# Norm stages reordered by halves, and the next stage's first loads, splits and router products placed inside them

## What was changed

In the norm, the inverse root is spread with transposes instead of matmuls against the identity, squares are taken per block of features and half, TensorE puts the first half's spread between the second half's sums, VectorE scales the first half before it inverts the second, and a first activation with the root function stands at the norm's start. The norm takes three new arguments: what SyncE, GpSimd and TensorE do inside its block for the stage behind it. The expert layers pass their first two chunk loads, the router's and the other small loads (now issued by SyncE instead of ScalarE), the memsets and the split of chunk 0, and the router's products. The projections and the layer 3 attention pass their first loads and the splits of their first 2 or 4 chunks (now all on GpSimd), and a fill with ones. Layer 1's feed-forward part loses two small blocks: the gains are loaded inside a norm, and the sum with the normed input is done inside the projection. The norm in front of layer 2's attention (n2a) and the one inside layer 3's attention (l3a_ln) get the new order alone.

```diff
-def norm(nc, core, name, src, center, eps, dst=None, gain=None, split=True, shift=None):
-
-
+def norm(nc, core, name, src, center, eps, dst=None, gain=None, split=True, shift=None, sync=None, gpsimd=None,
+         tensor=None):
 
 
     dst = core.xn if dst is None else dst
@@ -113,63 +112,91 @@
         mean_ready, xc_ready, sq_ready, var_ready, std_ready = map(sem, ("mean", "xc", "sq", "var", "std"))
         rstd_ready, spread, xn_ready, hi_ready, lo_ready, scaled = map(
             sem, ("rstd", "spread", "xn", "hi", "lo", "scaled"))
+        root_loaded = sem("root_loaded")
         sq = sb("sq", [P, DC, T])
         std = sb("std", [P, TB])
         rstd = sb("rstdv", [P, TB])
+        root = sb("root", [P, 1])
         xc = sb("xc_b", [P, DC, T]) if center else src
         block = ctx.enter_context(nc.Block())
         HB = TB // NH
 
+        if sync is not None:
+            @block.sync
+            def _(sp):
+                sync(sp)
+
         @block.tensor
         def _(pe):
+            def sum_squares(t):
+                for c in range(DC):
+                    mm = pe.matmul(core.bank[2 + t // HB][:, t % HB:t % HB + 1], sq[:, c, t * P:(t + 1) * P],
+                                   core.mean_w[:, 0:1], start=c == 0, stop=c == DC - 1)
+                return mm
+
+            def spread_inverse(h):
+                pe.wait_ge(rstd_ready, h + 1)
+                for b in range(HB):
+                    t = h * HB + b
+                    mm = pe.transpose(core.bank[4 + h][:, b * P:(b + 1) * P], rstd[:, t:t + 1].to_broadcast([P, P]),
+                                      core.ident[:, :])
+                mm.then_inc(spread, 1)
+
             if center:
                 for h in range(NH):
                     for c in range(DC):
                         mm = pe.matmul(core.bank[h][:, :], core.mean_w[:, :], src[:, c, half(h)],
                                        start=c == 0, stop=c == DC - 1)
                     mm.then_inc(mean_ready, 1)
-
-            for h in range(NH):
-                pe.wait_ge(sq_ready, h + 1)
-                for b in range(HB):
-                    t = h * HB + b
-                    for c in range(DC):
-                        mm = pe.matmul(core.bank[2 + h][:, b:b + 1], sq[:, c, t * P:(t + 1) * P],
-                                       core.mean_w[:, 0:1], start=c == 0, stop=c == DC - 1)
-                mm.then_inc(var_ready, 1)
-
-            for h in range(NH):
-                pe.wait_ge(rstd_ready, h + 1)
-                for b in range(HB):
-                    t = h * HB + b
-                    mm = pe.matmul(core.bank[4 + h][:, b * P:(b + 1) * P], rstd[:, t:t + 1].to_broadcast([P, P]),
-                                   core.ident[:, :], start=True, stop=True)
-                mm.then_inc(spread, 1)
+            pe.wait_ge(sq_ready, DC)
+            for t in range(HB):
+                mm = sum_squares(t)
+            mm.then_inc(var_ready, 1)
+            pe.wait_ge(sq_ready, 2 * DC)
+            sum_squares(HB)
+            sum_squares(HB + 1)
+            spread_inverse(0)
+            sum_squares(HB + 2)
+            sum_squares(HB + 3).then_inc(var_ready, 1)
+            spread_inverse(1)
+            if tensor is not None:
+                tensor(pe, xn_ready)
 
         @block.vector
         def _(dve):
+            def invert(h):
+                dve.wait_ge(std_ready, h + 1)
+                bl = slice(h * HB, (h + 1) * HB)
+                dve.reciprocal(rstd[:, bl], std[:, bl]).then_inc(rstd_ready, 1)
+
+            def scale(h):
+                dve.wait_ge(spread, h + 1)
+                if center:
+                    dve.wait_ge(xc_ready, DC * (h + 1))
+                for c in range(DC):
+                    dve.tensor_tensor(dst[:, c, half(h)], xc[:, c, half(h)], core.bank[4 + h][:, :],
+                                      ALU.mult).then_inc(xn_ready, 1)
+
             if center:
                 for h in range(NH):
                     dve.wait_ge(mean_ready, h + 1)
                     for c in range(DC):
                         dve.tensor_tensor(xc[:, c, half(h)], src[:, c, half(h)], core.bank[h][:, :],
                                           ALU.subtract).then_inc(xc_ready, 1)
-            for h in range(NH):
-                dve.wait_ge(std_ready, h + 1)
-                bl = slice(h * HB, (h + 1) * HB)
-                dve.reciprocal(rstd[:, bl], std[:, bl]).then_inc(rstd_ready, 1)
-            for h in range(NH):
-                dve.wait_ge(spread, h + 1)
-                if center:
-                    dve.wait_ge(xc_ready, DC * (h + 1))
+            invert(0)
+            scale(0)
+            invert(1)
+            if shift is not None:
+                dve.wait_ge(xn_ready, DC)
                 for c in range(DC):
-                    dve.tensor_tensor(dst[:, c, half(h)], xc[:, c, half(h)], core.bank[4 + h][:, :],
-                                      ALU.mult).then_inc(xn_ready, 1)
-                if shift is not None:
-                    dve.wait_ge(xn_ready, DC * (h + 1))
-                    for c in range(DC):
-                        dve.tensor_scalar(dst[:, c, half(h)], dst[:, c, half(h)], gain[:, c:c + 1],
-                                          shift[:, c:c + 1], ALU.mult, ALU.add).then_inc(scaled, 1)
+                    dve.tensor_scalar(dst[:, c, half(0)], dst[:, c, half(0)], gain[:, c:c + 1],
+                                      shift[:, c:c + 1], ALU.mult, ALU.add).then_inc(scaled, 1)
+            scale(1)
+            if shift is not None:
+                dve.wait_ge(xn_ready, 2 * DC)
+                for c in range(DC):
+                    dve.tensor_scalar(dst[:, c, half(1)], dst[:, c, half(1)], gain[:, c:c + 1],
+                                      shift[:, c:c + 1], ALU.mult, ALU.add).then_inc(scaled, 1)
             if split and gain is None:
                 for h in range(NH):
                     dve.wait_ge(hi_ready, DC * (h + 1))
@@ -185,6 +212,8 @@
 
         @block.gpsimd
         def _(pool):
+            if gpsimd is not None:
+                gpsimd(pool)
             if split and gain is None:
                 for h in range(NH):
                     pool.wait_ge(hi_ready, DC * h + 1)
@@ -193,10 +222,12 @@
 
         @block.scalar
         def _(act):
-            for h in range(NH):
+            act.activation(root[:, :], eps[:, :], ACT.Sqrt).then_inc(root_loaded, 1)
+            for n in range(DC * NH):
+                h, c = n // DC, n % DC
                 if center:
-                    act.wait_ge(xc_ready, DC * (h + 1))
-                act.activation(sq[:, :, half(h)], xc[:, :, half(h)], ACT.Square).then_inc(sq_ready, 1)
+                    act.wait_ge(xc_ready, n + 1)
+                act.activation(sq[:, c, half(h)], xc[:, c, half(h)], ACT.Square).then_inc(sq_ready, 1)
             for h in range(NH):
                 act.wait_ge(var_ready, h + 1)
...
+        def load(sp, c, slot):
+            sp.dma_start(raw[:, slot, :], w_dram[c]).then_inc(w_in[slot], 16)
+
+        def split_weights(pool, c, i, slot):
+            pool.wait_ge(w_in[slot], i * 16 + 16)
+            core.pool_copy(pool, wh[:, slot, :], raw[:, slot, 0:B]).then_inc(w_split, 1)
+            pool.tensor_copy(bias[:, slot, :], raw[:, slot, B:B + 2]).then_inc(w_split, 1)
+            pool.wait_ge(w_split, c * 3 + 2)
+            pool.tensor_tensor(wl[:, slot, :], raw[:, slot, 0:B], wh[:, slot, :].bitcast(F32),
+                               ALU.subtract).then_inc(w_split, 1)
+            pool.wait_ge(w_split, c * 3 + 3)
+            pool.sem_inc(raw_free, 1)
+
+        def first_loads(sp):
+            load(sp, 0, 0)
+            if routed:
+                sp.dma_start(gw[:, :, :], gate_w).then_inc(gate_in, 16)
+            load(sp, 1, 1)
+            if routed:
+                sp.dma_start(sel_raw[:, :], sel_w).then_inc(sel_in, 16)
+                if bias_row is not None:
+                    sp.dma_start(br[:, :], bias_row.partition_broadcast(P)).then_inc(bias_in, 16)
+                if b2_dram is not None:
+                    sp.dma_start(b2[:, :], b2_dram).then_inc(b2_in, 16)
+
+        def first_split(pool):
+            if routed:
+                pool.memset(parts[:, :, :], 0.0).then_inc(made, 1)
+                pool.wait_ge(made, 1)
+                pool.memset(parts[:, :, 96:97], 1.0).then_inc(made, 1)
+            split_weights(pool, 0, 0, 0)
+
+        def router(pe, normed):
+            pe.wait_ge(gate_in, 16)
+            for t in range(TB):
+                if t % (TB // NH) == 0:
+                    pe.wait_ge(normed, DC * (t // (TB // NH) + 1))
+                for c in range(DC):
+                    mm = pe.matmul(logits[:, t, :], core.xn[:, c, t * P:(t + 1) * P], gw[:, c, :],
+                                   start=c == 0, stop=c == DC - 1)
+            mm.then_inc(logits_ready, 1)
+
+        if routed:
+            before(sync=first_loads, gpsimd=first_split, tensor=router)
```

(219 more changed lines are left out.)

4 lines of the change are left out of this document (1 added, 3 removed).

## The program it belongs to

```python
def _layernorm(x, axis=-1, eps=1e-05):
    m = jnp.mean(x, axis=axis, keepdims=True)
    v = jnp.var(x, axis=axis, keepdims=True)
    return (x - m) / jnp.sqrt(v + eps)

def _rmsnorm(x, w):
    v = jnp.mean(x * x, axis=-1, keepdims=True)
    return x * jax.lax.rsqrt(v + EPS) * w

# layer 3, feed-forward (layers 0 and 2: softmax scores, other counts)
logits = x @ gate_weight.T
scores = jax.nn.sigmoid(logits)
...
cw = (jax.nn.one_hot(sel, NUM_EXPERTS, dtype=x.dtype) * w[..., None]).sum(1)
...
y = jax.nn.silu(x @ g.T) * (x @ u.T) @ d.T      # for each expert, we = its column of cw
acc = acc + we[:, None] * y
```

## Where the time went without the edit

| | |
|---|---|
| time, median of 3 runs | 2912.28 us (2910.21 to 2912.98) |
| the profiled execution's own time | 2908.62 us |
| its span in the trace | 2906.9 us |
| mean granted clock of TensorE | 0.914 |
| TensorE busy | 2564.2 us (88%) |
| VectorE busy | 1621.6 us (56%) |
| GpSimd busy | 1273.2 us (44%) |
| ScalarE busy | 1264.1 us (43%) |
| DMA | 82.18 MB, mean 28 GB/s |

### One profiled run, no edit

One profiled execution on the slowest core, in us unless ns is written; L12 is line 12 of the kernel. 1 busy time (PEld: TensorE's weight loads), 2 busy tenths in 40 slices (PEclk: granted clock), 3 DMA queues, 4 the chain that ended last, 5 costly groups with the idle time before them and its releaser, 6 DMA issues. The chain is left out here.

```text
span 2906.9 us, 41109 instructions
## 1 busy us (share of the span) xinstructions
PE 2564.2 (88%) x14578; PEld 1712.5 (59%) x14578; DVE 1621.6 (56%) x2144; ACT 1264.1 (43%) x2133; POOL 1273.2 (44%) x1110
## 2 busy tenths in 40 slices
PE   6887899785999999999868877889999988997798
PEld 4443677552444444444554435678888866775576
DVE  4653355465666766664335533477777745554455
ACT  4454333362555555545324652245655542332232
POOL 3000344273888888888411002255544523441143
PEclk8788899896999999999976978989999998998699
DMA  1000111113011011010000001010000001110011
GB/s 49 1 1 8 42 49 43 44 42 79 23 30 37 23 37 37 15 30 1 29 16 1 1 6 42 23 47 26 19 30 19 23 1 40 49 43 15 23 44 42
DMA packets 40143, 82.18 MB, mean 28 GB/s; under 512 B 7856, under 2 KB 21424, under 8 KB 39472
## 3 DMA queue, kind: packets, MB, share of 16 engines
q1 hardware_dynamic: 37392, 76.25, 9.3%
q10 hardware_dynamic: 2592, 3.82, 0.4%
HBM read 60.12 MB, written 3.15 MB: 22 GB/s over the span
## 5 line engine op out<-in xcount | busy, mean ns | idle before, releaser
L1866 DVE TENSOR_REDUCE a1h_mseg<-bank 128x2 f32<-128x1024 f32 x256 | 302.3, 1222 | 185.2 <-PE bank L1631 177.0
L1793 ACT ACTIVATE a1h_prob<-bank 128x512 f32<-128x512 f32 x440 | 246.6, 598 | 191.8 <-PE bank L1687 105.4
L1615 POOL TENSOR_TENSOR a_qk<-a_qk,a1h_prob 128x512 f32<-128x512 f32 x230 | 298.3, 1329 | 49.1 <-ACT a1h_prob L1793 49.1
L63 POOL TENSOR_TENSOR f_wh<-f_raw,ones_r 128x768 fp32r<-128x768 f32 (+1 forms) x74 | 111.3, 1504 | 409.2 <-PE bank L402 372.8
L391 PE MATMUL bank<-x_norm_h,f_wh 128*128 128x512 f32 x592 | 242.1, 409 | 10.0 <-POOL f_wl L359 9.8
L391 PE MATMUL bank<-x_norm_l,f_wh 128*128 128x512 f32 x592 | 237.2, 401 | 0.0
L391 PE MATMUL bank<-x_norm_h,f_wl 128*128 128x512 f32 x592 | 236.4, 399 | 0.0
L600 DVE SCALAR_TENSOR_TENSOR f_tf<-bank,f_bias,f_sg 128x512 f32<-128x512 f32 x148 | 111.0, 751 | 203.2 <-PE bank L391 182.4
L1700 PE MATMUL bank<-a1h_prob,a_v 128*64 128x512 f32 x880 | 215.0, 603 | 0.0
L1685 PE MATMUL bank<-a1h_ql,a1h_k 128*128 128x512 f32 x512 | 202.1, 395 | 0.0
L488 ACT ACTIVATE f_hhi<-f_hf 128x512 fp32r<-128x512 f32 x124 | 78.3, 632 | 271.7 <-DVE f_hf L608 271.5
(11 more groups left out here) (568 smaller groups left out, 6230.4 us busy)
## 6 DMA issues: line engine op xcount, KB each, us to landing
f_raw<-in_l_w_dram SPq DMA_DIRECT2D x66, 385.0 KB, 3.1
a1h_st_q<-a_qk SPq DMA_DIRECT2D x128, 128.0 KB, 2.4
a_qk<-l_keys SPq DMA_DIRECT2D x32, 128.0 KB, 2.6
l2a_qkraw<-in_l2a_wqk_dram SPq DMA_DIRECT2D x32, 128.0 KB, 2.1
l2a_vraw<-in_l2a_wvg_dram SPq DMA_DIRECT2D x8, 512.0 KB, 3.7
f_raw<-in_l_w_dram SPq DMA_DIRECT2D x8, 449.0 KB, 3.3
a1p_raw<-in_l1a_w_dram SPq DMA_DIRECT2D x20, 128.0 KB, 2.1
l_keys<-a_qk SPq DMA_DIRECT2D x4, 512.0 KB, 4.0
```

Of the source, the lines that this page charges most:

```text
L63: return pool.tensor_tensor(dst, src, one.to_broadcast(list(src.shape)), ALU.mult)
L1615: pool.tensor_tensor(out, first, slot_of[t % NP], ALU.add).then_inc(sum_done, 1)
L1793: act.activation(slot_of[t % NP], core.bank[2 + t % 3][:, :], ACT.Exp, scale=scale).then_inc(p_ready, 1)
L1866: dve.tensor_reduce(mseg[:, :, qb, s], spare(("A", n, k))[:, :, :], AX.X, ALU.max).then_inc(a_read, 1)
```

## Forecast, written ahead of the run

The prediction took the kernel around each norm to be bound by latency, with TensorE idle and the next stage's loads waiting for the norm's end. Gains of 27, 24, 8 and 13 us sum to 72 us, giving 2840 us, range 2817 to 2864.

## Timing with the edit

New time over old: 0.9758, so faster.

| | before | after |
|---|---|---|
| median | 2911.24 us (4 runs) | 2840.08 us (2836.24 to 2842.26, 4 runs) |
| ratio | | 0.9758, 95% interval 0.974 to 0.9776 |
| span of the profiled execution | 2906.9 us | 2837.9 us |
| mean granted clock of TensorE | 0.914 | 0.924 |
| TensorE busy | 2564.2 us | 2542.1 us |

A forecast was written before the change was run, and what follows sets the result against it.

The forecast's parts named there:

- Expert layers start about 9 us earlier each, 27 us in all: Three routed layers: chunk 0's loads and split run under the norm, router's products end 2 to 3 us behind its tail.
- Waits of the projections and of layer 3's attention shrink from 44.1 to 20 us: TensorE's first-split waits, 11.7, 12.2, 11.3 and 8.9 us, keep about 5 us each for norm's end and border; gain 24 us.
- Layer 1's feed-forward part, 8 us: TensorE's 9.8 us wait in front of layer 1's feed-forward should shrink to under 2 us, for 8 us.
- Layer 1's two dropped blocks, left without a price: Dropping two blocks in layer 1 would add a little to the gain; unpriced, outside the 72 us sum.
- Norms, 13 us: Inside ten norms the 1.28 us table load leaves the chain and halves overlap better: 1.3 us each, 13 us.
- GpSimd's load inside the norm as the way to the other side: GpSimd's splits and fills slow VectorE, delay low parts; root table reloads for squares: about 2920 us; chance of slower 0.02.

## Afterwards

### Why the prediction was right, and where one step was wrong

The change made the kernel 71 us faster, from 2911.24 to 2840.08 us, and the forecast was 2840 us. The main cause is the one that it named: the next stage's first loads, splits and router products run inside the norm, under its latency. With this alone and the old norm the kernel took 2847.6 us, 63 us less than the 2910.7 us of the kernel before. In that run layer 1's two small blocks are gone too, which is worth a few us (below). The new norm alone took 2891.7 us, 19 us less (10 to 24 by its interval). The times from the norms' starts to the first products behind them sum to 259.9 us before, 199.0 us with the work ahead alone, 245.3 us with the new norm alone, and 189.3 us with both; these are called the border times below.

- **Expert layers start about 9 us earlier each, 27 us in all: right.** With the work ahead alone, the times to the first expert product fell from 28.2, 27.5 and 27.1 us to 19.8, 17.3 and 17.9 us, 27.8 us in all; in the changed kernel they fell by 26.0 us. The router's products ended 3.0 us behind the norm's last low part (295.22 against 292.20 us), as forecast. Yet their place is the smaller share: with the products moved back behind the norm the three starts were 9.6 us later together, and the kernel 7 us slower. In that kernel TensorE's wait ahead of the router's products was 11.7 us over the three layers, for the norm's end and the block border (all engines end a stage before any starts the next), where it had been 23.4 us for the load of their weights: the loads, which this border had forced behind the norm, gave the other large share.
- **Waits of the projections and of layer 3's attention shrink from 44.1 to 20 us: right.** They became 9.8 us for two, 4.7 and 3.9 us, 18.4 us in all. About 3.6 to 4.0 us of each is the time from the last spread to the norm's end, as forecast; the block border, estimated at somewhat over 1 us, left 0.3 us in layer 3's attention and 0.7 to 1.5 us in the projections. With the work ahead alone, these four border times fell by 24.2 us, the forecast having been 24.
- **Layer 1's feed-forward part, 8 us: nearly right.** The time from the split ahead of it to its first product fell from 24.9 to 18.3 us, and to 17.6 us with the work ahead alone. Its wait of 9.8 us became 2.5 us, where under 2 us were forecast.
- **Layer 1's two dropped blocks, left without a price: partly counted already.** One of them, the sum with the normed input, took 2.29 us of VectorE inside the 12.2 us wait of a projection that the forecast had shrink to 5 us, so it belonged to the 24 us. The other had held the gains' load: from layer 1's output product to the norm behind it the time fell by 2.1 us.
- **Norms, 13 us: the size lies inside the measured 10 to 24 us, but the reason given was wrong.** The step said that the 1.28 us table load leaves the chain of each of ten norms and that the halves overlap a little better. The kernel before loads the table for the root in only eight of the ten. With the early load alone in the kernel before, it took 2914.2 us against 2910.7 us, no gain: in layer 0's expert norm the inverse root of the first half was ready 1.1 us before TensorE had ended the second half's sums, which stood ahead of the spread in its program. The order by halves does let the first half's spread through, but delays the second half's sums and root; with early load, finer squares and the new order, and matmuls for the spread, the kernel took 2910.8 us, again no gain. Only the transposes, put into this, made it 2891.7 us: they halve the recorded products of a spread (4 for a half in 0.63 us at the high clock and 1.12 us at the low one, where matmuls took 8 in 1.14 and 2.07 us), and the second half's spread stands in the chain. The forecast did not price them at all. What the transposes would give in the old order was not run. Beside the work ahead the new norm added less than by itself: 2847.6 against 2840.1 us, 7.5 us, with intervals that overlap (0.9765 to 0.9807 and 0.974 to 0.9776), and 9.7 us by the border times of the traces. A size of 13 us is thus allowed by the runs, and not confirmed by them.
- **GpSimd's load inside the norm as the way to the other side: it didn't come about.** In layer 0's expert norm the split of chunk 0 ended at 283.47 us, 4.2 us before GpSimd's first low part at 287.69 us, and VectorE's subtractions took 1.28 us for two, as before. The table was loaded once in that norm, at its start, and not again for the squares.

On the table load, the Trainium skill, page "ScalarE: Activation LUTs", section "What ACT_TABLE_LOAD costs", gives about 1283 ns, and about 1380 ns of drain on top, for each switch to another set. The trace agrees with the load's 1.28 us and shows no such drain: in layer 0's expert norm before, the square ended at 292.71 us, the load began at 292.73 us and ended at 294.01 us, and the root began at 294.02 us. Here the measurement decides. That a load of this length can be worth nothing is shown by the run with the early load alone. On the transposes, the Trainium skill, page "TensorE: Matmul & The Clock Gate", section "Terms", calls the transpose mode four times faster for float32. The rows here give 1.8 times against matmuls with the identity (1.14 to 0.63 us and 2.07 to 1.12 us for four 128x128 spreads, with half the recorded products), and the measurement decides.

That the forecast met the time to 0.1 us is luck at the scale of the clock. The two small attention stages, which no kernel changed, took 206.8 to 215.3 us each over the eight traces, from their first product to the first of the output product behind them; here is a window around such a stage in layer 0 as the changed kernel ran it (window, length, busy us and instructions of TensorE, weight loads, VectorE, ScalarE, GpSimd, granted clock, DMA share, GB/s):

```profile
51.00:260.00 209.00, 170.84 (x1477) 89.34 (x1478) 110.04 (x146) 113.67 (x229) 12.13 (x10) 0.84 0.01 2
```

and with the router's products moved back:

```profile
52.00:267.00 215.00, 179.18 (x1476) 92.43 (x1476) 110.14 (x146) 113.87 (x229) 11.66 (x9) 0.79 0.01 2
```

The work is the same and the granted clock lower. So a difference of 5 us between two medians says little here, and the border times in the traces are read beside them. They scatter too, being from one trace each. When the router's products were moved back, the time to layer 1's first projection, which this doesn't touch, fell from 19.1 to 15.0 us, and that to layer 3's attention rose from 13.8 to 17.9 us. In the kernel with the early load alone, and in that with the new order and matmuls for the spread, the border times sum to 268.4 and 268.2 us against 259.9 us before, though their medians lie within 4 us of the kernel before. A sum of border times is thus good to some 8 us, which leaves the main cause standing and the small shares rough. The small attentions also account for much of the difference between parts and whole: the two parts' medians add to 82 us where the whole gives 71, and in the traces these stages had fallen by 5.8 us with the new norm alone and 3.8 us with the work ahead alone, but by 1.4 us with both; the border times add to 75.5 us against 70.6.

What stays open: the loads were never left behind the norm by themselves. With the first chunks' splits alone moved back into the next stage, the kernel took 2852.45 us, 12 us more than the changed kernel. By difference, 63 us less 7 for the router's place and these 12 for the splits, some 44 us go to the loads, the small set-up work and the two blocks that layer 1 lost; by the border times it is 60.9 less 9.6 and 15.9, some 35 us. This is a subtraction between kernels, not a run: the 63 us were measured with the old norm and the 7 and 12 us with the new one, and a part undone by itself costs only what the other parts don't hide. How much of the norms' gain is the clock was not separated either.

### What to carry to other kernels

At a border where all engines join, issue the next stage's loads, splits and small products from inside the stage before it: the waits of 9 to 12 us shrank to the 4 to 5 us of the norm's tail and the block border, and in layer 0's expert norm VectorE's and GpSimd's own steps took as long as before (low parts of 2.37 against 2.35 us, and 1.27 us on both). Before shortening a step, look at what stands ahead of its consumer in the consumer's own program; a 1.28 us step was worth nothing while TensorE had sums queued there. And look at both ends of a reordering by halves: here it moved time from one half to the other and gained nothing by itself. With the spreads as transposes too, the kernel gained 19 us; whether the transposes would have done that in the old order stays open.

### What the hardware showed that was not expected

- A spread of four 128x1 columns by transposes is recorded as 4 products in 0.63 us, by float32 matmuls as 8 in 1.14 us; at the lower clock 1.12 and 2.07 us.
- The same mean products run at quite different granted clocks after the same idle time. Layer 3's first norm in the kernel before, mostly at the low level (1.2 GHz; the granted clock was 0.50 in its first 2.45 us):

```profile
2638.55 6.36 PE L128 MATMUL bank<-x_resid,mean_w 128*128 128x512 f32 x8 [3.51 <-PEq L3057]
```

and in the changed kernel, at the high level (2.4 GHz; the granted clock was 1.00):

```profile
2589.87 3.67 PE L148 MATMUL bank<-x_resid,mean_w 128*128 128x512 f32 x8 [3.51 <-PEq L3127]
```

TensorE had been idle for 3.51 us before both. It went the other way in layer 2's attention norm, which got the new order and nothing ahead: its eight mean products took 5.37 us before and 6.69 us after, with TensorE idle for 3.88 and 3.90 us ahead of them, and the way to the first attention product rose from 19.3 to 21.0 us.
